# Additive attention scores as two interleaved 64-row products, with new orders of work on every engine

## The diff under test

- The products add_scores of the two pairs of heads are issued together. Each uses 64 of the 128 rows of f_t and pick_r (rows 0 to 63 for heads 0 and 1, rows 64 to 127 for heads 2 and 3), and the instructions of the two alternate; there are as many as before. One semaphore tells of both.
- For this the weight wf_w holds the score columns four times, so that the product f_t has high parts and low remainders in both halves; the correction on VectorE is now one instruction over all 128 rows, with a column low_rows of 0 or -1 that says which rows are remainders.
- The order of work in a turn, and the bank of each product, are other ones on TensorE, ScalarE, VectorE and GpSimd. The loop has 11 double turns, and the first eight turns and the last groups (now from two turns earlier on) are written out one by one, with orders and banks of their own (OTHER_PLACES).
- The preparation is finer: the transposed head weights land in two halves, the sums over weights, the output head's score weights and the small weights' low parts stand at chosen places among the first turns, and a low part of wh_w moves from GpSimd to VectorE.

```diff
 PRODUCTS = [
-    ("add_scores_0", "b6", "A", "leaky_0"), ("add_scores_1", "b5", "A", "leaky_1"),
-    ("proj", "b7", "E", "y2_ready"), ("qk_scores_0", "d0", "C", "qk_exp_0"), ("qk_scores_1", "d1", "C", "qk_exp_1"),
-    ("ffn1", "b4", "D", "hid_high"), ("wh2_0", "b5", "B", "wh2_ready_0"), ("h_t", "b6", "D", "h_t_ready"),
-    ("ffn2", "b4", "D", "y_ready"), ("wh2_1", "b7", "B", "wh2_ready_1"), ("wh_0", "d0", "A", "wh_ready_0"),
-    ("wh_1", "d1", "A", "wh_ready_1"), ("p_t_0", "b5", "A", "p_t_ready_0"), ("p_t_1", "b4", "A", "p_t_ready_1"),
-    ("qk_probs_t_0", "d0", "C", "qk_pt_ready_0"), ("v", "b6", "C", "v_ready"),
-    ("f2_t", "b4", "B", "f2_t_ready"), ("gat_0", "d1", "A", "gat_ready_0"),
-    ("x1_t", "b6", "D", "x1_t_low"), ("add2_scores", "b4", "B", "add2_sum_f"), ("qk_probs_t_1", "d0", "C", "qk_pt_ready_1"),
-    ("f_t", "b5", "X", "f_t_low"), ("q", "b7", "D", "q_ready"), ("mha_t", "b6", "C", "mha_t_low"),
-    ("gat_1", "d0", "A", "gat_ready_1"), ("p2_t", "b4", "B", "p2_t_ready"), ("k", "b5", "D", "k_ready"),
-    ("gat2", "b4", "B", "gat2_ready"),
+    ("add_scores_0", "b4", "A", "leaky_0"), ("add_scores_1", "b7", "A", "leaky_1"),
+    ("wh2_0", "b6", "B", "wh2_ready_0"), ("qk_scores_0", "d0", "C", "qk_exp_0"),
+    ("qk_scores_1", "d1", "C", "qk_exp_1"), ("ffn1", "b5", "D", "hid_high"), ("h_t", "b6", "D", "h_t_ready"),
+    ("wh2_1", "b7", "B", "wh2_ready_1"), ("ffn2", "b5", "D", "y_ready"), ("v", "b6", "C", "v_ready"),
+    ("wh_0", "d0", "A", "wh_ready_0"), ("wh_1", "d1", "A", "wh_ready_1"), ("p_t_0", "b7", "A", "p_t_ready_0"),
+    ("p_t_1", "b5", "A", "p_t_ready_1"), ("f2_t", "b4", "B", "f2_t_ready"),
+    ("qk_probs_t_0", "d0", "C", "qk_pt_ready_0"), ("proj", "b6", "E", "y2_ready"),
+    ("add2_scores", "b5", "B", "add2_sum_f"), ("qk_probs_t_1", "d0", "C", "qk_pt_ready_1"),
+    ("gat_0", "d1", "A", "gat_ready_0"), ("gat_1", "d0", "A", "gat_ready_1"), ("p2_t", "b6", "B", "p2_t_ready"),
+    ("x1_t", "b5", "D", "x1_t_low"), ("mha_t", "b4", "C", "mha_t_low"), ("gat2", "b6", "B", "gat2_ready"),
+    ("q", "b5", "D", "q_ready"), ("f_t", "b7", "X", "f_t_low"), ("k", "d1", "D", "k_ready"),
 ]
 PLACE = {product: place for product, place, _, _ in PRODUCTS}
-LAST_PLACES = {
...
@@ -122,10 +154,10 @@
           WqT, bq, WkT, bk, WvT, bv, WoT, bo, eye, pick, pick2, out):
     NB = x.shape[0]
     NG = NB // G
-    FULL = LAGS["E"] + 3
-    TURNS = (NG - FULL) // 2
-    LOOPED = NG
-    assert FULL + 2 * TURNS == NG and x.shape[1:] == (P, F)
+    FULL = LAGS["O"] + 2
+    LAST = NG - 2
+    TURNS = (LAST - FULL) // 2
+    assert FULL + 2 * TURNS == LAST and x.shape[1:] == (P, F)
 
     x_groups = x.rearrange("(g b) n c -> n g b c", b=G)
...
@@ -388,27 +433,30 @@
 
         @block.tensor
         def _(pe):
-            held = {place: (by_name[last_read], NG - LAGS[stage]) for _, place, stage, last_read in PRODUCTS}
+            held = {}
             by_product = {product: last_read for product, _, _, last_read in PRODUCTS}
...
@@ -455,18 +504,21 @@
             def chunks(pair, index):
                 return [[index(t, k) for k in range(KC)] for t in pair]
 
-            def add_scores(hp, g, it):
-                pe.wait_ge(*read(f"add_scores_{hp}", it, g))
-                ps = at(f"add_scores_{hp}", g)
-                by_graph = ps[:, 0:512].rearrange("p (h b m) -> p b h m", h=2, b=G)
+            def add_scores(g, it):
+                for hp in range(2):
+                    pe.wait_ge(*read(f"add_scores_{hp}", it, g))
+                halves = [(hp, at(f"add_scores_{hp}", g), slice(hp * HALF, (hp + 1) * HALF)) for hp in range(2)]
                 for b in range(G):
-                    pe.matmul(by_graph[:, b], f_t[:, b, :], pick_r[:, 2 * hp:2 * hp + 2, :],
-                              start=(b == 0), stop=False, skip_group_check=True)
+                    for hp, ps, rows in halves:
+                        by_graph = ps[:, 0:512].rearrange("p (h b m) -> p b h m", h=2, b=G)
+                        pe.matmul(by_graph[:, b], f_t[rows, b, :], pick_r[rows, 2 * hp:2 * hp + 2, :],
+                                  start=(b == 0), stop=False, skip_group_check=True)
                 for h in range(2):
-                    mm = pe.matmul(ps[:, h * G * P:(h + 1) * G * P], pick_r[:, HA + 2 * hp + h, :],
-                                   f_t[:].rearrange("p b n -> p (b n)"), start=False, stop=True,
-                                   skip_group_check=True)
-                mm.then_inc(pe_done[f"add_scores_done_{hp}"], 1)
+                    for hp, ps, rows in halves:
+                        mm = pe.matmul(ps[:, h * G * P:(h + 1) * G * P], pick_r[rows, HA + 2 * hp + h, :],
+                                       f_t[rows].rearrange("p b n -> p (b n)"), start=False, stop=True,
+                                       skip_group_check=True)
+                mm.then_inc(pe_done["add_scores_done"], 1)
 
             def qk_scores(g, it):
                 n_c = g.plus(1).value()
...
+            pe.wait_ge(prepared["wf_steps"], 6)
+            f_product(group[0], None)
+            out_scores(1)
+            keep_busy(3)
+            add_scores(group[0], None)
+            wh_product(0, group[0], None)
...
+            def body(g, it):
+                add_scores(g["A"], it)
+                wh2_product(0, g["B"], it)
+                qk_scores(g["C"], it)
+                ffn1(g["D"], it)
+                h_transposed(g["D"], it)
+                wh2_product(1, g["B"], it)
+                ffn2(g["D"], it)
+                v_product(g["C"], it)
+                wh_product(0, g["A"], it)
+                wh_product(1, g["A"], it)
+                pe.wait_ge(dve_done["add_norm"], g["A"].plus(1).value())
+                probs_transposed(0, g["A"], it)
+                probs_transposed(1, g["A"], it)
+                f2_transposed(g["B"], it)
+                qk_probs_transposed(0, g["C"], it)
+                proj(g["E"], it)
+                add2_scores(g["B"], it)
+                qk_probs_transposed(1, g["C"], it)
+                gat_product(0, g["A"], it)
+                gat_product(1, g["A"], it)
+                add2_probs_transposed(g["B"], it)
+                x1_transposed(g["D"], it)
+                mha(g["C"], it)
+                gat2_product(g["B"], it)
+                qk_product("q", wq_w, g["D"], it)
+                f_product(g["X"], it)
+                qk_product("k", wk_w, g["D"], it)
+
+            loop(pe, body)
+            last = [Count(NG - 1 - back) for back in range(8)]
+            for _, place, stage, last_read in PRODUCTS:
+                held[place] = (by_name[last_read], LAST - LAGS[stage])
+            add_scores(last[2], None)
...
             def slope(hp, g):
-                act.wait_ge(pe_done[f"add_scores_done_{hp}"], g.plus(1).value())
+                act.wait_ge(pe_done["add_scores_done"], g.plus(1).value())
                 act.activation(flat(add_p[:, 2 * hp:2 * hp + 2], "h b m"), at(f"add_scores_{hp}", g)[:, 0:512], ACT.Copy,
...
             def head_score_weights():
                 dve.wait_ge(prepared["head_scores"], 1)
                 scores = bank["b7"][:, 0:KC * HA * 2].rearrange("p (k h t) -> p k h t", k=KC, h=HA)
-                for c in (0, LOW):
+                for c in (0, LOW, HALF, HALF + LOW):
                     dve.tensor_copy(stage_f[:, :, c:c + 2 * HA].rearrange("p k (t h) -> p k h t", h=HA), scores)\
-                        .then_inc(prepared["head_scores_copied"], 1)
-                dve.wait_ge(prepared["head_scores_copied"], 2)
-                dve.tensor_copy(wf_w[:, :, 0:HALF], stage_f[:, :, 0:HALF]).then_inc(prepared["wf_high"], 1)
-                dve.wait_ge(prepared["wf_high"], 1)
-                dve.tensor_tensor(wf_w[:, :, HALF:P], stage_f[:, :, 0:HALF], wf_w[:, :, 0:HALF].bitcast(F32), ALU.subtract)\
-                    .then_inc(prepared["wf_parts"], 1)
+                        .then_inc(prepared["wf_steps"], 1)
+                dve.wait_ge(prepared["wf_steps"], 4)
+                dve.tensor_copy(wf_w[:], stage_f[:]).then_inc(prepared["wf_steps"], 1)
+                dve.wait_ge(prepared["wf_steps"], 5)
+                scores, high = [t[:].rearrange("p k (a r) -> p k a r", a=2) for t in (stage_f, wf_w)]
+                dve.tensor_tensor(high[:, :, :, 2 * HA:4 * HA], scores[:, :, :, 0:2 * HA], high[:, :, :, 0:2 * HA].bitcast(F32),
+                                  ALU.subtract).then_inc(prepared["wf_steps"], 1)
...
             def f_low(g):
                 dve.wait_ge(act_done["f_t_high"], g.plus(1).value())
-                low = flat(f_t[LOW:LOW + 2 * HA], "b n")
-                dve.tensor_tensor(low, at("f_t", g)[LOW:LOW + 2 * HA, 0:G * P], low.bitcast(F32), ALU.subtract)\
-                    .then_inc(dve_done["f_t_low"], 1)
+                rows = flat(f_t[:], "b n")
+                dve.scalar_tensor_tensor(out=rows, in0=rows.bitcast(F32), scalar=low_rows[:, 0:1], in1=at("f_t", g)[:, 0:G * P],
```

(360 more changed lines are left out.)

1245 lines of the change are left out of this document (799 added, 446 removed), and 56 rows, old and new, of tables (LAST_PLACES, OTHER_PLACES).

## The computation

```python
# layer 0: four additive-attention heads, one additive output head, a feed-forward part
def _gat_heads(x, adj, W, a):
    Wh = jnp.einsum('bnf,hfo->bhno', x, W)
    f1 = jnp.einsum('bhno,ho->bhn', Wh, a[:, :O])
    f2 = jnp.einsum('bhno,ho->bhn', Wh, a[:, O:])
    e = f1[:, :, :, None] + f2[:, :, None, :]
    e = jnp.where(e > 0, e, LEAKY_ALPHA * e)
    e = jnp.where(adj[None, None] > 0, e, NEG_INF)
    attn = jax.nn.softmax(e, axis=-1)
    return jnp.einsum('bhnm,bhmo->bhno', attn, Wh)
h = jax.nn.elu(_gat_heads(enc_inputs, adj, W_heads, a_heads))       # 4 heads of 256
out = jax.nn.elu(_gat_heads(h, adj, W_out[None], a_out[None])[:, 0])
y = jnp.maximum(out @ w1 + b1, 0.0) @ w2 + b2 + out
# then the layer norm with gamma and beta
# layer 1: masked dot-product attention, 8 heads of 32
scores = jnp.einsum('bhqd,bhkd->bhqk', q, k) * scale
scores = jnp.where(mask, -jnp.inf, scores)
out = jnp.einsum('bhqk,bhkd->bhqd', jax.nn.softmax(scores, axis=-1), v)
# and the whole
x = _layernorm(x + layer0(x, adj)); x = _layernorm(x + layer1(x, adj))
```

## The kernel as it stood

| | |
|---|---|
| median of 3 runs | 1107.18 us (1105.68 to 1107.41) |
| profiled execution | 1107.02 us, span 1105.2 us |
| TensorE (PE) busy | 1072.4 us, 97% |
| VectorE (DVE) busy | 972.0 us, 88% |
| ScalarE (ACT) busy | 879.2 us, 80% |
| GpSimd (POOL) busy | 361.0 us, 33% |
| mean granted TensorE clock | 0.999 of full speed |

### One profiled run, no edit

How to read it: one execution, slowest core, us unless ns; L and a number is a source line. 1 busy time by engine, 2 the same in 40 slices (tenths; PEclk the granted TensorE clock), 3 DMA queues, 4 the chain that set the end, 5 groups by cost and what they waited for, 6 DMA issues and landing times.

```text
span 1105.2 us, 27666 instructions
## 1 busy us (share of the span) xinstructions
PE 1072.4 (97%) x9622; PEld 1003.5 (91%) x9622; DVE 972.0 (88%) x3404; ACT 879.2 (80%) x2736; POOL 361.0 (33%) x494
## 2 busy tenths in 40 slices
PE   8989999999999999999999999999999999999985
PEld 8878999999999999999999999999999999999975
DVE  4578888999998999998899999899999899998897
ACT  5558878878877888887887887887887788888676
POOL 1332333322333322333323233333233332233442
PEclk9999999999999999999999999999999999999999
DMA  8000000010000000000000000000000000000000
GB/s 279 20 20 21 21 30 2 29 30 30 29 28 13 16 28 28 28 28 27 1 28 28 28 28 28 0 28 28 28 28 28 7 21 28 28 19 20 1 21 30
DMA packets 27893, 32.37 MB, mean 29 GB/s; under 512 B 2710, under 2 KB 23450, under 8 KB 27594
## 3 DMA queue, kind: packets, MB, share of 16 engines
q1 hardware_dynamic: 27200, 31.47, 9.2%
q10 hardware_dynamic: 650, 0.34, 0.1%
HBM read 23.41 MB, written 8.39 MB: 29 GB/s over the span
## 4 chain that ended last, share of the span: by engine, by line
PE 91%; DVE 3%; ACT 3%; issue 1%; DMA 0%; POOL 0%; POOLq 0%; DVEq 0%; ACTq 0%
PE b L445 24%; PE d L436 16%; PE b L452 12%; PE d L615 11%; PE d L573 5%; PE b L436 4%; PE b L689 3%; PE d L484 3%; PE b L670 3%; PE b L563 2%; PE b L463 1%; PE b L466 1%; PE b L626 1%; PE b L533 1%; PE b L606 1%
## 5 line engine op out<-in xcount | busy, mean ns | idle before, releaser
L907 ACT ACTIVATE qk_p<-d,qk_max 128x128 f32<-128x128 f32 x480 | 171.3, 436 | 1.1 <-DVE qk_max L1368 1.1
L1222 POOL TENSOR_TENSOR h_res<-h_res,b_r 128x256 f32<-128x256 f32 x64 | 51.6, 826 | 309.9 <-ACT h_res L937 309.9
L907 ACT ACTIVATION_READ_ACCUMULATOR qk_p<-d,qk_max 128x1 f32 x480 | 132.8, 277 | 0.0
L615 PE MATMUL d<-add_pt,wh 128*128 128x128 f32 x1024 | 127.6, 278 | 0.5 <-issue 0.3
L615 PEld LDWEIGHTS d<-add_pt,wh 128*128 128x128 f32 x1024 | 119.1, 192 | 7.0 <-issue 6.3
L445 PE MATMUL b<-wo_w_high,gat_gp_high 128*128 128x258 f32 x504 | 123.8, 283 | 1.0 <-issue 1.0
L445 PE MATMUL b<-wo_w_low,gat_gp_high 128*128 128x258 f32 x504 | 123.8, 283 | 0.0
L1208 POOL TENSOR_TENSOR vare<-mv,eps 128x2 f32<-128x2 f32 x96 | 33.9, 353 | 273.8 <-DVE mv L1339 273.8
L1368 DVE CUSTOM_DVE_ANT_0 d<-d,mask 128x128 f32<-128x128 f32 x480 | 120.8, 326 | 0.3 <-issue 0.3
L1256 POOL TENSOR_TENSOR gat_gp_low<-gat_g,gat_gp_high 128x1024 fp32r<-128x1024 f32 x32 | 76.1, 2378 | 119.5 <-ACT gat_gp_high L997 119.5
L942 ACT ACTIVATE wh<-d 128x1024 f32<-128x1024 f32 x64 | 67.9, 1063 | 52.0 <-PE d L436 51.9
(11 more groups left out here) (249 smaller groups left out, 3532.2 us busy)
## 6 DMA issues: line engine op xcount, KB each, us to landing
x_in<-in_xT SPq DMA_DIRECT2D x32, 256.0 KB, 3.2
x_res<-in_x SPq DMA_DIRECT2D x32, 256.0 KB, 3.2
out_x<-out_s SPq DMA_DIRECT2D x31, 256.0 KB, 2.2
gat_g<-in_W_headsT SPq DMA_DIRECT2D x1, 1024.0 KB, 5.3
wh<-in_W_heads SPq DMA_DIRECT2D x2, 512.0 KB, 8.8
qk_p<-in_W_outT SPq DMA_DIRECT2D x1, 1024.0 KB, 10.4
shared<-in_W_out SPq DMA_DIRECT2D x1, 1024.0 KB, 12.7
qk_pt<-in_w SPq DMA_DIRECT2D x2, 256.0 KB, 9.0
```

The source lines that it names most:

```text
L615: mm = pe.matmul(ps[:, k * P:(k + 1) * P], wh[:, b, k * P:(k + 1) * P], add_pt[:, k // KC, b, :], start=True, stop=True)
L907: a = act.activation(qk_p[:, r, ob, b, :], at(f"qk_scores_{half}", g)[:, j * P:(j + 1) * P], ACT.Exp, bias=mx[:, j:j + 1], scale=-1.0, acc ...
```

## Measured

New time over old: 1.0221, so slower.

The changed kernel takes 1131.67 us (median of 4 runs, 1128.8 to 1133.29) against 1107.26 us before: 24.4 us slower, ratio 1.0221 with a 95% interval of 1.0197 to 1.0245. The forecast was 1077 us.

What follows compares the result with a forecast made beforehand. The prediction took TensorE to bound the kernel. From 1107.2 us it subtracted 25 us for shorter score products and 5 us for the new orders, giving 1077 us, range 1064 to 1090.

Steps and rivals of the forecast that it cites:

- TensorE bounds, and a shorter product shortens the run nearly one for one: Steady stretches: TensorE busy 99.5 of 100 us, so shorter products shorten the run, while VectorE keeps its 8% slack.
- 54.3 us of score products halve, 25 us are won: Additive scores on TensorE, 32 groups: 54.3 us becomes 27 to 31 us, a gain of 23 to 27, taken as 25.
- Two strips of rows side by side: Score products on TensorE: two 64-row strips run 1.75 to 2 times as fast; four strips had given 3.5 times.
- VectorE and ScalarE keep the same work, which costs nothing: Same elements per partition; the f_t correction goes from 8 to 128 rows, 0.42 us each, removing nothing and costing nothing.
- The orders can only win TensorE's idle time, 5 us of 28: TensorE idles about 11 us in the first 100 us and 17 in the last 56; new orders win 5 us.
- The way to be slower, with new waits of 0.2 us a group, 1113 us: 64-row products don't run side by side and tighter turns open waits: 1107 + 6 = 1113 us; slower given 0.05.

## Review

### Why the prediction was wrong

The forecast was 1077 us, 30 us faster. The kernel got slower, from 1107.3 to 1131.7 us, because the new order of work put GpSimd's low part of the attention result (gat_gp_low, 2.39 us) at the same time as VectorE's low part of the next input (x_t_low). Both take two inputs from SBUF. The VectorE instruction stretched from 0.67 to 2.46 us, and TensorE waited 0.89 us for it in each of the 22 turns of the loop. With one wait added that keeps the two apart, and nothing else changed, VectorE's instruction took 0.69 us, a turn 32.17 instead of 33.46 us, and the kernel 1102.4 us. So this overlap cost 29.3 us, 28.4 of them in the loop. The wait itself is 0.89 of the 1.29 us a turn; the other 0.40 us came with it and weren't split up.

Outside the loop the same thing happens at other places. With GpSimd's wide instructions cut to two columns, which leaves out work that the result needs, the kernel took 1083.1 us, 19 us less than with the added wait. 18 of these 19 us lie ahead of the loop: the first of its regular turns begins its projection onto the four heads at 228.2 instead of 246.5 us. There 26 entries of VectorE's timeline are longer beside a wide GpSimd instruction, by 26 us in all, and the chain of work that ends last runs through nearly all of them and through no wide GpSimd instruction.

The Trainium skill, page "SBUF — State Buffer", section "Who interferes with whom", states that a VectorE instruction with two SBUF inputs contends with a GpSimd instruction that reads SBUF, that the pair of ports they share is an exclusive lock, and that the order of issue decides who blocks. The traces agree: GpSimd's instruction started at 529.17 us and ended at 531.56, VectorE's started at 529.64, and ended 0.55 us behind the other. VectorE's other x_t_low instruction takes one input from PSUM and kept its 0.69 us; in the kernel before it ran beside a wide GpSimd instruction in most turns (509.36 us, beside one of 1.43 us from 509.13).

Point by point:

- **"TensorE bounds, and a shorter product shortens the run nearly one for one": wrong for the old loop.** TensorE was busy 99.5% there. With only the 64-row products put into the old order, they took 0.26 us less in a turn, but 0.33 us came back as waits ahead of two groups of transposes: a turn went from 32.86 to 32.90 us, the run from 1107.0 to 1109.7 us. TensorE ran only a little ahead of VectorE, whose stretch of 17.1 us without a wait ends in the scores that the first of these groups waits for. The score products aren't in that path.
- **"54.3 us of score products halve, 25 us are won": the term was mis-sized.** The 54.3 us add up the busy time of two rows of pipelined products, each of which overlaps its neighbours, and dividing by their number, as the section on the profile before says, gives 0.21 us a product. From start to start a product costs 0.118 us, the 256 products 30 us. Half of that is 15 us, 0.47 us a turn, and of this half 0.39 us a turn goes into the two changes of row size, about 0.2 us at each border. In the new order, with the overlap out of the way, going back to 128 rows made a turn 0.17 us longer, 3.7 us in 22 turns, and the run 2.4 us longer (1104.8 against 1102.4 us). That is what the 64-row products are worth there.
- **"Two strips of rows side by side": right.** Pairs started 3 ns apart and took 0.117 us a pair. It needed no alternation: issued one half behind the other they took 1.7 us more in the whole run, 0.05 us a turn.
- **"VectorE and ScalarE keep the same work, which costs nothing": right for the work, wrong for the time.** The correction over 128 rows took 0.44 us for 0.42. But how long an instruction takes depends on what runs beside it, and the orders of all engines were new. This is the step that decided the sign; no term of the sum had room for it, and it cost 29.3 us by the run with the added wait.
- **"The orders can only win TensorE's idle time, 5 us of 28": wrong both ways.** Without the overlap the new loop took 32.34 us a turn with 128 rows and 32.17 with 64, against 32.86 and 32.90 in the old order: 0.5 to 0.7 us a turn, 11 to 16 us in 22 turns, far more than 5. A pause of 0.17 us a turn that the old order has is part of it (2.6 us in 15 turns); the rest wasn't split up. And the first turns, where idle time was to be won, lost it: 1787 products in the first 240 us for 1857.
- **The way to be slower, with new waits of 0.2 us a group, 1113 us:** the right kind of event, six times too small, and put down to tighter turns, where the traces show an instruction that another engine lengthens. The wait and what came with it cost 1.29 us a turn.

The time of 1083 us with GpSimd's work cut short is near the forecast of 1077, but that is chance: it leaves out work, and the gain comes from the orders and hardly from the halved products.

### What to carry to other kernels

When the orders of several engines change together, list for the new order which VectorE instructions with two SBUF inputs can fall on a wide GpSimd instruction, and look above all at those that TensorE waits for. A wait on the engine that has slack removes the overlap, and cost nothing here: TensorE then worked 660 us without a pause. Take the price of a pipelined product from start to start, not from the busy time of its row, and count the borders where its number of rows differs from that of its neighbours. A busy share of 99% doesn't say that less work makes the turn shorter: put the shorter work in alone and look at the turn, and look whether the shortened work lies in the path that closes the turn.

### What the hardware showed that I had not expected

- **A change of row size on TensorE costs about 0.2 us at each border.** Starts of 128-row products of 256 columns lie 0.12 us apart. Going to 64 rows, the first gap between starts was 0.21 us and the next 0.22 us; going back, 0.21 and 0.22 us again. The Trainium skill, page "TensorEngine Tiling (Array Packing)", section "Key Properties", states that changing the tiling mode drains the engine; the gaps agree with that.
- **Row halves overlap without alternation, and out of order.** Four products of one half and then four of the other, in each of 32 groups, cost 0.05 us a turn more than alternating ones. The trace has products of the second half starting ahead of products of the first half that the program issues before them, in pairs 11 to 14 ns apart.
- **A start 0.1 us earlier decides who blocks, with one input too.** In the changed kernel VectorE's cast of the attention result (one SBUF input) and GpSimd's sum of input and beta start together. Where the cast started first (301.01 against 301.11 us) it took 0.69 us; where GpSimd did (267.42 against 267.50 us), the cast took 1.20 us. So instructions with a single SBUF input can belong on the list as well.
- **The clock fell behind a pause of TensorE.** In the changed kernel the granted clock was 0.50 of full speed, 1.2 GHz, from 225 to 228.3 us, right behind a pause of 1.90 us that ended at 224.66 us. In the loop it was 2.4 GHz in all kernels, so the clock has no part in the longer turns.
